# Attention output of 30 chunks: split into two half-precision planes and transposed by DMA

## The chip, the cores and the metric

The kernel runs on one core of a Trainium2 chip. The metric is the device time of one launch in microseconds (us), of which the median of several runs counts. The engines are named as in the profile: PE is TensorE, PEld its weight loads, DVE VectorE, ACT ScalarE, POOL GpSimd, SP SyncE, which here only issues DMAs.

## What is computed

The input `x` is 4 images of 256 channels, 128 x 128, in float32. Cut to what matters:

```python
out = bilinear_resize(x, 64, 64)
out = relu(bn(conv1x1(out, conv1_w)))                 # a: 256 channels, N = 4096 positions
q, k, v = conv1x1(a, q_w, q_b), conv1x1(a, k_w, k_b), conv1x1(a, v_w, v_b)   # q, k: 32 channels
attn = softmax(einsum('bdi,bdj->bij', q, k))
out = gamma * einsum('bcj,bij->bci', v, attn) + a
out = bn(conv1x1(relu(bn(out)), conv2_w))
return relu(bilinear_resize(out, 128, 128) + x)
```

## The kernel before

**Batches, chunks and steps.** The four images are worked through as batches b = 0 to 3. A batch begins with a change-over (`enter`): conv1, the queries, keys and values, and the first row maxima. Then come 8 blocks (`blk`), one for each chunk of 512 queries, n = 0 to 7; g = 8b + n numbers the chunks of all batches, 32 in all. A block has 32 steps t, one for each 128 keys. In step t TensorE multiplies the probabilities of those keys, split into a high half `ph` and a low half `pl` in float16, with the values `vh` and `vl` (L1310 to L1312, twelve matmuls into four banks `acc`), computes the energies for step t + 3 (L1176, bank `et`, two buffers), and up to two matmuls for the maxima of the next chunk (L1164). ACT makes exponentials of the energies (L493, L494), DVE subtracts to get `pl` (L808). TensorE may write the energies of a step only when DVE is done with the low part of two steps earlier, since `et` has two buffers.

**After the last step of a chunk** the four banks are divided by the row sums into `osb` (ACT L650 for three, DVE L1001 for the fourth): 128 queries per partition block, 256 channels along the free dimension, float32. The next block then works on this output, beside its own steps: in steps 1 and 5 (`T_OT`) TensorE transposes the two channel halves into the bank `wrk` (`out_transposes`, L1189, four 128 x 128 transposes each); in steps 2 and 6 DVE adds `gamma` times the result to `a` into `hbuf` (`residual`, L819); in steps 4 to 10 ACT applies batch norm and relu, once into `hh` in float16 (`high_h`, L508) and once into `hbuf` (`relu_h`, L514); in steps 18 and 19 DVE forms the low half `hl` (`low_h`, L825); in steps 21 and 23 TensorE runs conv2 (L1199 to L1201) and ACT takes its result into `win` (`bn3`, L533). For the last chunk of a batch this work stands in the change-over of the next one.

**Pieces.** The output image leaves in pieces of 8 rows by 128 channels, four per block. For each, POOL interpolates (`up_piece`, L388 to L405, from `win` into `y2` and `ct`, two buffers each), SP has loaded the shortcut from `x` into `xres` (L317, four buffers), DVE adds in four instructions (`add_piece`, L899 and L902) at the steps of `T_ADD`, and ACT stores. DVE's first add of piece j waits for POOL's whole piece j; the first adds of pieces 0 to 3 stand at steps 1, 7, 13 and 21, in the last block of a batch at 4, 14, 22 and 29. Between them POOL also reduces the next batch's image, four pieces per block (`down_piece`, L368 to L378), which SP loads into `xin` (L334, two buffers). POOL's order in a block is: up piece 0, down piece 0, up piece 1, down piece 1, and so on. The last batch has no next image.

**Queues.** Every engine has its program in an order written out by hand; waits are on semaphores, and an instruction behind a waiting one waits too. SP's order in a block is: image load 0, shortcut load 0, image load 1, shortcut load 1, and so on; image load i waits until POOL has reduced piece i - 2.

```python
            def enter(b):
                pass
...
                for j in range(PIECES):
                    if not (isinstance(b, int) and b == B - 1):
...
                        sp.dma_start(xin[:, j % 2], dram_rows(x, b + 1, j % 2, (n * 2 + j // 2) * DR, DR)).then_inc(
                            xin_ld[j % 2], 16)
                    if j in ups:
                        load_shortcut(j, *ups[j])
```

## Time and profile before

| | us |
|---|---|
| median of 3 runs | 2334.91 |
| the three runs | 2334.65, 2334.91, 2338.2 |
| profiled execution, span from first to last instruction | 2333.4 |
| PE busy in it | 2260.8 |
| DVE busy in it | 1829.5 |
| ACT busy in it | 1761.8 |
| POOL busy in it | 1720.7 |

The profile is of one execution of its own; its time is known as the span, which leaves out what lies before the first and after the last instruction. Busy times are sums over the span of work that overlaps. Matmuls are drawn with the length of their pipeline, so how long one occupies TensorE is read from start to start.

### The profile page before, as it was taken

What the parts mean: (1) busy time and instruction counts of PE and PEld (TensorE: products, weight loads), DVE (VectorE), ACT (ScalarE), POOL (GpSimd) and SP (SyncE); (2) the same over time, 40 slices, a digit from 0 to 9 for tenths busy, and PEclk for the clock granted to TensorE, in tenths of its full rate; (3) what the DMA queues carried; (4) which work ended last, traced back from release to release, by engine and by line L of the source; (5) the groups of instructions that cost most, each with busy time, mean ns of one, the idle gap of its engine ahead of it and who ended that gap; (6) DMA issues with size and microseconds to landing.
All of it is one profiled execution on the core that took longest, in us unless ns stands there. A gap on an engine that the chain in (4) does not pass through costs nothing.

```text
span 2333.4 us, 48794 instructions
## 1 busy us (share of the span) xinstructions
PE 2260.8 (97%) x16126; PEld 1650.5 (71%) x16126; DVE 1829.5 (78%) x3390; ACT 1761.8 (76%) x3389; POOL 1720.7 (74%) x1610
## 2 busy tenths in 40 slices
PE   5879999999999999999999999999999999999998
PEld 2457777777567777777847777777765777777774
DVE  7676688887668888888657888888866788888888
ACT  5568888888657888888756888888865788888874
POOL 7994459998369999999728999999945454444465
PEclk8999999999999999999999999999999999999999
DMA  6312113332102332233301233323310212222422
GB/s 205 119 55 65 37 54 108 108 107 92 55 26 102 109 107 95 105 108 108 109 1 59 105 109 108 108 99 108 109 55 1 71 66 65 71 72 72 153 91 99
DMA packets 59275, 204.13 MB, mean 87 GB/s; under 512 B 8752, under 2 KB 9840, under 8 KB 59120
## 3 DMA queue, kind: packets, MB, share of 16 engines
q1 hardware_dynamic: 41696, 138.93, 18.4%
q10 hardware_dynamic: 17424, 63.45, 6.8%
q8 instruction: 59, 0.97, 0.2%
q14 instruction: 96, 0.79, 0.1%
HBM read 135.24 MB, written 67.11 MB: 87 GB/s over the span
## 4 chain that ended last, share of the span: by engine, by line
PE 85%; DVE 5%; ACT 3%; issue 1%; DVEq 0%; ACTq 0%
PE acc L1310 19%; PE acc L1312 19%; PE acc L1311 19%; PE et L1176 9%; PE emx L1164 5%; PE acc L1229 3%; PE wrk L1164 3%; PE acc L1221 2%; PE wrk L1199 1%; PE wrk L1201 1%; PE wrk L1200 1%; PE wrk L1189 1%; DVE qs L912 1%; DVE ks L912 1%; ACT qs L573 1%
## 5 line engine op out<-in xcount | busy, mean ns | idle before, releaser
L1310 PE MATMUL acc<-vh,ph 128*128 128x257 f16 x4096 | 1120.2, 273 | 1.8 <-DVE vl L929 1.1
L1312 PE MATMUL acc<-vh,pl 128*128 128x257 f16 x4096 | 1116.2, 272 | 0.0
L1311 PE MATMUL acc<-vl,ph 128*128 128x256 f16 x4096 | 1110.8, 271 | 0.0
L493 ACT ACTIVATE ph<-et 128x512 f16<-128x512 f32 x1024 | 611.2, 597 | 275.7 <-PE et L1176 269.2
L808 DVE TENSOR_TENSOR pl<-et,ph 128x512 f16<-128x512 f32 x1024 | 702.0, 686 | 141.1 <-ACT et L494 138.1
L494 ACT ACTIVATE et<-et 128x512 f32<-128x512 f32 x1024 | 606.7, 592 | 0.0
L1311 PEld LDWEIGHTS acc<-vl,ph 128*128 128x128 f16 x4096 | 401.0, 98 | 263.9
L1310 PEld LDWEIGHTS acc<-vh,ph 128*128 128x128 f16 x4096 | 400.7, 98 | 63.6 <-DVE vl L929 2.2
L1312 PEld LDWEIGHTS acc<-vh,pl 128*128 128x128 f16 x4096 | 395.3, 97 | 56.3
L405 POOL TENSOR_TENSOR ct<-cd,uw 128x512 f32<-128x512 f32 x246 | 344.5, 1421 | 90.7 <-DVE xres L902 84.1
L1176 PE MATMUL et<-qs,ks 98*128 (+1 forms) x1024 | 389.8, 381 | 8.7 <-DVE pl L808 8.6
L502 ACT ACTIVATE above<-emx 128x512 f32<-128x512 f32 x448 | 266.2, 594 | 50.6 <-PE emx L1164 33.4
L787 DVE CUSTOM_DVE_ANT_0 above<-wrk,above 128x512 f32<-128x512 f32 x308 | 211.3, 686 | 66.6 <-PE wrk L1164 63.4
L398 POOL TENSOR_TENSOR y<-win,rt 128x512 f32<-128x512 f32 x123 | 170.6, 1387 | 104.6 <-DVE xres L899 97.4
L388 POOL TENSOR_TENSOR rd<-win 128x320 f32<-128x320 f32 x123 | 127.7, 1039 | 159.5 <-ACT win L533 159.3
L899 DVE TENSOR_TENSOR xres<-xres,y 128x512 f32<-128x512 f32 x242 | 236.0, 976 | 0.0
L902 DVE CUSTOM_DVE_ANT_0 xres<-xres,ct 128x512 f32<-128x512 f32 x242 | 224.5, 930 | 0.0
L787 DVE CUSTOM_DVE_ANT_0 above<-emx,above 128x512 f32<-128x512 f32 x140 | 96.8, 692 | 122.3 <-PE emx L1164 120.7
L393 POOL TENSOR_TENSOR rt<-rd,uw 128x256 f32<-128x256 f32 x246 | 169.1, 708 | 9.6
L1164 PE MATMUL emx<-kd,qm 96*128 96x512 f16 x448 | 170.6, 381 | 1.0 <-DVE mx L787 1.0
L368 POOL TENSOR_TENSOR xin<-xin 128x512 f32<-128x512 f32 x110 | 149.7, 1361 | 14.0 <-DMA xin<-in_x 12.5
L372 POOL TENSOR_TENSOR xin<-xin 128x512 f32<-128x512 f32 x110 | 151.9, 1381 | 8.6
(190 smaller groups left out, 2826.3 us busy)
## 6 DMA issues: line engine op xcount, KB each, us to landing
xres<-in_x SPq DMA_DIRECT2D x139, 512.0 KB, 4.6
out<-xres ACTq DMA_DIRECT2D x121, 512.0 KB, 2.6
xin<-in_x SPq DMA_DIRECT2D x110, 512.0 KB, 3.7
xr<-in_x SPq DMA_DIRECT2D x7, 512.0 KB, 7.6
out<-xr SPq DMA_DIRECT2D x6, 512.0 KB, 2.6
out<-xr SPq DMA_DIRECT2D x2, 256.0 KB, 2.1
osb<-in_L_conv_conv_w SPq DMA_DIRECT2D x1, 256.0 KB, 7.8
osb<-in_L_conv_v_w SPq DMA_DIRECT2D x1, 256.0 KB, 7.8
```

Of the source, the lines that this page charges most:

```text
L405: last = ops.tensor_tensor(ct_[:, :, :, parity], cd_[:, :, parity:parity + S], wt, ALU.mult)
L493: ops.activation(ph[:, t % 4, :], et[t % 2][:, :], ACT.Exp)
L494: ops.activation(et[t % 2][:, :], et[t % 2][:, :], ACT.Exp).then_inc(p_rdy, 1)
L502: ops.activation(above[:, p % 2, :], (emx, wrk)[MAX_BANK[u]][:, :], ACT.Relu).then_inc(above_rdy, 1)
L787: ops.tensor_tensor_reduce(above[:, p % 2, :], (emx, wrk)[MAX_BANK[u]][:, :], above[:, p % 2, :], 1.0, LOWEST, ALU.add, ALU.max, mx[:, p % ...
L808: ops.tensor_tensor(pl[:, t % 4, :], et[t % 2][:, :], ph[:, t % 4, :], ALU.subtract).then_inc(pl_rdy, 1)
L899: ops.tensor_tensor(xs4, xs4, y2[:, rs].unsqueeze(3).broadcast_to([P, UR // 2, S, 2]), ALU.add).then_inc(up_v, 1)
L1164: mm(bank[:, :], qm[:, it * P:(it + 1) * P], keys, start=True, stop=True).then_inc(emx_rdy if taken else above_in, 1)
L1176: mm(et[t % 2][:, :], ks[0:3 * D + 2, t * P:(t + 1) * P], qs[0:3 * D + 2, bass.ds(n * IB, IB)], start=True, stop=True).then_inc(et_rdy, 1)
L1310: mm(acc[it][:, 0:C + 1], ph[:, tt % 4, pt], vh[:, tt, 0:C + 1], start=tt == 0, stop=False)
L1311: mm(acc[it][:, 0:C], ph[:, tt % 4, pt], vl[:, tt, :], start=False, stop=False)
L1312: last = mm(acc[it][:, 0:C + 1], pl[:, tt % 4, pt], vh[:, tt, 0:C + 1], start=False, stop=tt == JT - 1)
```

## The change

The output of chunks 0 to 29 is no longer transposed by TensorE. ACT copies `osb` in float16 into a high plane, DVE subtracts to get a low plane (both lie in `hbuf`, 512 float32 per half being 1024 float16), and SP issues one transposing DMA for each plane, into `hh` and `hl`. DVE then adds `gamma` times the high plane to `a`, and `gamma` times the low plane to that, in four instructions instead of two. ACT's relu steps move to later steps. In the change-over the same work is placed between conv1 and the maxima. The last two chunks keep the old way.

```diff
+        def out_part(plane):
+            return hbuf[:, plane, :].bitcast(F16)
+        def by_half(t):
+            return t.rearrange("p (h i c) -> p i h c", h=CH, i=IT)
+        out_by_half = osb[:].rearrange("p i (h c) -> p i h c", h=CH)
+        def turned_by_dma(g):
+            return g < NB * B - 1
...
+            def turn(g):
+                at_least(sp, cv_rdy, g * 2 - 2)
+                for plane, (part_rdy, dst) in enumerate(((out_high, hh), (out_low, hl))):
+                    sp.wait_ge(part_rdy, g)
+                    sp.dma_start_transpose(dst[:].rearrange("p h (i c) -> p (h i) c", c=P), out_part(plane)).then_inc(turned, 16)
+
             def enter(b):
-                pass
+                if b:
+                    turn(b * NB)
...
                     if j in ups:
                         load_shortcut(j, *ups[j])
+                    if j == 0 and c > 0 and turned_by_dma(b * NB + n):
+                        turn(b * NB + n)
...
+            def split_high(g):
+                act.wait_ge(acc_out, g * (IT - 1))
+                act.wait_ge(acc_out_v, g)
+                at_least(act, hl_rdy, g * 2 - 2)
+                ops.activation(by_half(out_part(0)), out_by_half, ACT.Copy).then_inc(out_high, 1)
...
-                        if i == 1 and not is_first(b):
+                        if i == 5 and not is_first(b):
...
+                    if c > 0 and t == T_SPLIT_HIGH and turned_by_dma(g):
+                        split_high(g)
+                    if c > 0 and t in t_high:
+                        high_h(g - 1, t_high.index(t))
...
+            def split_low(g):
+                dve.wait_ge(out_high, g)
+                ops.tensor_tensor(by_half(out_part(1)), out_by_half, by_half(out_part(0)), ALU.subtract).then_inc(out_low, 1)
+
+            def turned_residual(chunk, n, half, part):
+                dve.wait_ge(turned, 32 * (chunk + 1))
+                if part == 0:
+                    ops.scalar_tensor_tensor(hbuf[:, half, :], hh[:, half, :], vg[:, 3:4], a[:, half, n * IB:(n + 1) * IB], ALU.mult,
+                                             ALU.add).then_inc(res_part, 1)
+                else:
+                    dve.wait_ge(res_part, chunk * 2 + (half + 1))
+                    ops.scalar_tensor_tensor(hbuf[:, half, :], hl[:, half, :], vg[:, 3:4], hbuf[:, half, :], ALU.mult,
+                                             ALU.add).then_inc(ot_done, 1)
...
-                    if c > 0 and t in (T_OT[0] + 1, T_OT[1] + 1):
+                    if is_last(b, c) and t in (T_OT[0] + 1, T_OT[1] + 1):
                         residual(g - 1, n - 1, T_OT.index(t - 1))
+                    if c > 0 and turned_by_dma(g):
+                        if t == T_SPLIT_LOW:
+                            split_low(g)
+                        if t in T_RESIDUAL:
+                            turned_residual(g - 1, n - 1, *divmod(T_RESIDUAL.index(t), 2))
...
             def leave(b):
                 if b < B - 1:
-                    for half in range(2):
-                        residual(b * NB + (NB - 1), NB - 1, half)
+                    split_low(b * NB + NB)
...
-                            if i < 2 and not is_first(b):
-                                out_transposes(b * NB, i)
...
-                            if u == FIRST_IN_WRK:
-                                at_least(pe, ot_done, g * 2)
...
-                    if c > 0 and t in T_OT:
+                    if is_last(b, c) and t in T_OT:
                         out_transposes(g, T_OT.index(t))
...
     if vector:
+        at = seq.index(("qk", 1))
+        seq[at:at] = [("residual", i) for i in range(4)]
...
-T_HIGH = (4, 8)
-T_RELU = (6, 10)
+T_SPLIT_HIGH, T_SPLIT_LOW = 1, 2
+T_RESIDUAL = (6, 9, 12, 15)
+T_HIGH = (10, 16)
+T_RELU = (11, 17)
+T_HIGH_LAST = (4, 8)
```

## Rows read from the trace of the kernel before

**Rows 1.** The page: busy time by engine, and the chain that ended last.
```profile
PE 2260.8 (97%) x16126; PEld 1650.5 (71%) x16126; DVE 1829.5 (78%) x3390; ACT 1761.8 (76%) x3389; POOL 1720.7 (74%) x1610
...
PE 85%; DVE 5%; ACT 3%; issue 1%; DVEq 0%; ACTq 0%
```

**Rows 2.** Windows of one block: busy us by engine, clock, DMA share, GB/s.
```profile
560.60:612.70 52.10, 52.10 (x432) 42.03 (x430) 34.79 (x54) 38.51 (x73) 32.65 (x31) 1.00 0.29 102
1058.22:1118.37 60.15, 60.15 (x474) 45.75 (x473) 50.55 (x95) 49.63 (x94) 57.33 (x53) 1.00 0.29 105
1995.90:2056.10 60.20, 60.20 (x475) 45.66 (x473) 49.36 (x96) 49.64 (x94) 28.40 (x28) 1.00 0.21 70
```
The engines stand in the order PE, PEld, DVE, ACT, POOL. The windows are batch 0's last block, n = 6 of batch 1, and n = 2 of batch 3.

**Rows 3.** Timeline of PE in block n = 6: start, length, instruction.
```profile
1057.81 0.27 PE L1310 MATMUL acc<-vh,ph 128*128 128x257 f16 x1
...
1061.11 0.60 PE L1189 MATMUL wrk<-ident,osb 128*128 128x128 f32 x4
1061.55 0.27 PE L1310 MATMUL acc<-vh,ph 128*128 128x257 f16 x1
...
1086.49 0.38 PE L1176 MATMUL et<-qs,ks 98*128 x1
```

**Rows 4.** Groups by line and shape: count, busy us, mean ns, idle before.
```profile
L819 DVE SCALAR_TENSOR_TENSOR hbuf<-wrk,vg,a 128x512 f32<-128x512 f32 x63 | 46.8, 743 | 8.8 <-PE wrk L1189 8.8
...
L922 DVE SCALAR_TENSOR_TENSOR vl<-xr,vg,vh 128x1024 f16<-128x1024 f32 x8 | 11.3, 1418 | 0.0
...
L587 ACT ACTIVATE vh<-xr,vg 128x1024 f16<-128x1024 f32 x8 | 8.7, 1135 | 4.8 <-issue 4.8
```

**Rows 5.** The instructions of line L899: ns at least, median, at most.
```profile
L899 DVE TENSOR_TENSOR xres<-xres,y x242: 674/935/1799, 299.5 to 2296.8; 128x512 f32<-128x512 f32 x121
```

**Rows 6.** Timeline of ACT in the same block, step 1.
```profile
1060.43 0.60 ACT L502 ACTIVATE above<-emx 128x512 f32<-128x512 f32 x1
1060.98 0.60 ACT L493 ACTIVATE ph<-et 128x512 f16<-128x512 f32 x1
```

**Rows 7.** Timeline of DVE in the same block; in brackets idle time and releaser.
```profile
1063.84 0.74 DVE L819 SCALAR_TENSOR_TENSOR hbuf<-wrk,vg,a 128x512 f32<-128x512 f32 x1
...
1071.31 0.74 DVE L819 SCALAR_TENSOR_TENSOR hbuf<-wrk,vg,a 128x512 f32<-128x512 f32 x1
...
1083.18 1.06 DVE L899 TENSOR_TENSOR xres<-xres,y 128x512 f32<-128x512 f32 x1
1084.60 0.69 DVE L787 CUSTOM_DVE_ANT_0 above<-wrk,above 128x512 f32<-128x512 f32 x1 [0.36 <-PE wrk L1164]
...
1085.22 0.69 DVE L808 TENSOR_TENSOR pl<-et,ph 128x512 f16<-128x512 f32 x1
...
1100.84 0.69 DVE L787 CUSTOM_DVE_ANT_0 above<-emx,above 128x512 f32<-128x512 f32 x1 [1.75 <-PE emx L1164]
```

**Rows 8.** Timeline of POOL: the first instruction of each image piece.
```profile
1059.04 1.31 POOL L368 TENSOR_TENSOR xin<-xin 128x512 f32<-128x512 f32 x1
...
1074.52 1.26 POOL L368 TENSOR_TENSOR xin<-xin 128x512 f32<-128x512 f32 x1
...
1089.40 1.72 POOL L368 TENSOR_TENSOR xin<-xin 128x512 f32<-128x512 f32 x1
...
1105.57 1.27 POOL L368 TENSOR_TENSOR xin<-xin 128x512 f32<-128x512 f32 x1
```

**Rows 9.** Timeline of SP: the load of image piece 1 for block n = 6.
```profile
1036.90 0.33 SPq L334 DMA_DIRECT2D xin<-in_x  x1
```

**Rows 10.** DMA issues: count, KB each, median us from issue to landing.
```profile
xres<-in_x SPq DMA_DIRECT2D x139, 512.0 KB, 4.6
...
xin<-in_x SPq DMA_DIRECT2D x110, 512.0 KB, 3.7
...
out<-xr SPq DMA_DIRECT2D x2, 256.0 KB, 2.1
osb<-in_L_conv_conv_w SPq DMA_DIRECT2D x1, 256.0 KB, 7.8
```

More of the change, by code:

```diff
@@ L144, in attention_block_kernel @@
         ot_rdy, ot_done, h_rdy = sem("ot_rdy"), sem("ot_done"), sem("h_rdy")
+        out_high, out_low, turned, res_part = sem("out_high"), sem("out_low"), sem("turned"), sem("res_part")
         h_fixed, h_fixed_rdy, h_fixed_sum, w2_rdy = (sem(n) for n in ("h_fixed", "h_fixed_rdy", "h_fixed_sum", "w2_rdy"))
@@ L629, in blk @@
                 before = [before[j] for j in before if j >= len(store_steps(g - 1))]
+                t_high = T_HIGH_LAST if is_last(b, c) else T_HIGH
                 for t in range(JT):
-                    if c > 0 and t in T_HIGH:
-                        high_h(g - 1, T_HIGH.index(t))
+                    if c > 0 and t == T_SPLIT_HIGH and turned_by_dma(g):
+                        split_high(g)
+                    if c > 0 and t in t_high:
+                        high_h(g - 1, t_high.index(t))
                     t_relu = T_RELU_LAST if is_last(b, c) else T_RELU
@@ L658, in leave @@
             def leave(b):
-                pass
+                if b < B - 1:
+                    split_high(b * NB + NB)
             walk(enter, blk, leave)
@@ L812, in copy_queries @@
                 ops.tensor_copy(qm[:, :], qs[0:3 * D, bass.ds(n * IB, IB)]).then_inc(qm_rdy, 1)
+            def split_low(g):
[10 more added lines that the diff above has]
+                                             ALU.add).then_inc(ot_done, 1)
             def residual(chunk, n, half):
-                dve.wait_ge(ot_rdy, chunk * 2 + (half + 1))
-                at_least(dve, cv_rdy, chunk * 2)
+                dve.wait_ge(ot_rdy, (chunk - (NB * B - 2)) * 2 + (half + 1))
+                dve.wait_ge(cv_rdy, chunk * 2)
                 bank = wrk if chunk < NB * B - 1 else last_bank(half)
@@ L964, in enter @@
                         shift_rows(b * NB, 0)
+                    elif kind == "residual":
+                        turned_residual(b * NB - 1, NB - 1, *divmod(i, 2))
                     elif kind == "energies" and i < 2:
@@ L1184, in out_transposes @@
                 if not half:
-                    at_least(pe, y_rdy, g * 2 - 2)
+                    pe.wait_ge(y_rdy, g * 2 - 2)
                 if half and bank is wrk:
@@ L1256, in enter @@
                         pe.wait_ge(amax_rdy, b + 1)
-                        at_least(pe, ot_done, b * (2 * NB))
+                        if not is_first(b):
+                            pe.wait_ge(y_rdy, b * (2 * NB) - 2)
                         for h in range(CH):
```

## The prediction

> **What bounds the kernel now.** Four views, in this order. First the page's busy shares and its chain [rows 1]: TensorE is busy 97% of the span and makes up 85% of the chain that ended last. Then the windows by block [rows 2], where a block is one chunk of 512 queries: in an inner block TensorE is busy for the whole 60.15 us, at granted clock 1.00, so whatever is taken from TensorE there shortens the block, as long as nobody else needs 60 us. But GpSimd (POOL) is busy 57.33 us in the same block of the second batch, VectorE (DVE) 50.55, ScalarE (ACT) 49.63. In the fourth batch, which prepares no next image, POOL falls to 28.40. Third, the TensorE timeline at one block's start [rows 3]; this block (batch 1, n = 6) starts at 1057.81, which I call B. Fourth, the same block on the other queues [rows 6 to 9]. There POOL works piece after piece without a gap, and SP loads for it far ahead.
>
> **What is removed.** The four transposes of one half start at 1061.11 and the next matmul at 1061.55 [rows 3]: 0.44 us of TensorE. Two halves make 0.88 us per chunk, 30 chunks 26.4 us. That is the most the edit can give: 2308.5. On DVE, the two old residuals go: 0.74 each [rows 4], about 0.66 from start to start.
>
> **What is added on ACT and DVE.** The high plane is one ACT copy of 128x1024. The nearest row is L587, the same shape: 1.13 us [rows 4]. It is inserted at step 1 ahead of L502, which stood at 1060.43 [rows 6], so it ends near B+3.75 and pushes that step's exponentials from 1060.98 to about 1062.1; these end near 1063.2, just when DVE wants them. So it is hidden, once. The low plane is one DVE subtraction of 128x1024 from SBUF; the nearest row is L922, mean 1.42 [rows 4]. It takes the place of the first old residual, at 1063.84 or B+6.0 [rows 7], and ends at B+7.45. The four new residuals read two SBUF operands each. L899 is the nearest: 0.67 at best, median 0.94, 1.80 at worst [rows 5], since POOL works beside it. I take 0.85 from start to start, and 0.6 as the floor. One stands at step 6, where an old one stood; those at 9, 12 and 15 are new. DVE gains 1.4 + 4 x 0.85 - 1.3 = 3.5 us, to 54 of 59.3. That fits on average, but between 1083.18 and 1100.84 DVE idles 0.36 and then 1.75 only at the end [rows 7].
>
> ScalarE's relu steps are only moved, from steps 4 to 10 to steps 10 to 17, each right behind the residual that it needs. The cover is ACT's 10 us of idle time per block [rows 2]; if a residual comes late, ACT waits in front of its exponentials. I cost it at nothing beyond the stall below. conv2 keeps its steps.
>
> **What is added on SP, and what waits behind it.** Here lies the cost. SP's loop over the four pieces of a block now issues, behind piece 0, both transposes, and waits for the low plane of *this* block before the second. Behind that waiting instruction stand the image loads and shortcut loads of pieces 1 to 3. Before, the load of piece 1 for this block went out at 1036.90 [rows 9], 20.9 us before the block began, and POOL used it from 1059.04, B+1.2 [rows 8]. Now it cannot go out before B+7.45. What is late next, in order:
>
> 1. The low transpose is issued at about B+7.5. Its price is not in the trace. The nearest rows are transfers of 256 KB: 2.1 us for a store, 7.8 us for loads in the crowded start [rows 10]. I take the lower, because at this point of the run the rings carry little (DMA share 0.29 [rows 2]).
> 2. The image load behind it needs 3.7 us from issue to landing [rows 10]: B+11.5 if the transpose costs the queue nothing, B+13.6 with 2.1 us in front. I take B+12.5.
> 3. POOL reduces piece 1 and interpolates piece 2. The four such rounds of a block fill 60.15, so 15.0 on average; three of them are 15.5, 14.9 and 16.2 [rows 8], which leaves 13.6 for the fourth. Piece 2 is ready at B+27.5 (25.1 with the shortest round and the earliest landing, 29.8 with the longest and the latest).
> 4. DVE adds piece 2 at step 13. It stood at 1083.18 [rows 7], and with 0.88 saved on TensorE it comes at B+24.5. DVE waits 3.0 us (0.6 to 5.3).
> 5. DVE is in order, and behind this add stand the low parts of the probabilities, for which TensorE waits. Reserve: the one at 1085.22 takes 0.60 from start to start and so ended 0.67 before the energies at 1086.49 that need it [rows 3, 7], and DVE had idled 0.36 ahead of it: 1.0 us. The residual at step 15 then adds 0.85 with no gap left to take it. TensorE stalls 3.0 + 0.85 - 1.0 = 2.85 us (0.45 to 5.2).
>
> Net per such block +2.85 - 0.88 = +2.0 us (-0.4 to +4.3). The blocks concerned add piece 2 at step 13 and load an image: n = 3 to 6 of batch 0, n = 1 to 6 of batches 1 and 2, 16 blocks: +32 us. The transposed data themselves are wanted at step 6, 1071.31 [rows 7], now B+12.6; with the low plane landing by B+10 to B+12 no wait follows. The shortcut of piece 1 lands at about B+13 (4.6 us [rows 10]) for step 7, within the reserve.
>
> **The other blocks.** Two blocks of batch 0 without such adds give the whole 0.88: -1.8. Six of batch 3, where POOL is free [rows 2], give 0.6 each, as the three new residuals eat part of the reserve: -3.6. The last blocks of three batches (52.10 us, DVE busy 34.79 [rows 2]) give 0.88: -2.6. At the three batch changes TensorE saves 0.88 and DVE gets residuals between conv1's results; I take nothing (2 either way each). Sum: +32 - 8 = +24. The profiled execution's span is 2333.4, 1.5 under the median of the runs, so I add to the median: 2334.9 + 24 = 2359 us.
>
> **Rivals.**
>
> *The hold is hidden, and the kernel is faster.* If the image load lands at B+11.5, POOL makes the short round and the residuals run at 0.6, DVE waits 0.6 and TensorE stalls 0.2: -0.7 in the 16 blocks, -11 in all, and -8 elsewhere, so 2316; with no stall anywhere 2308.5. It decides for faster when piece 2 is ready before about B+25.7. For it: TensorE has no idle time in a block, so each microsecond saved shows. Against it: POOL has under 3 us of slack in 60 [rows 2]. 0.20.
>
> *DVE and POOL are the bound by themselves, with loads in time.* Three more two-operand SBUF instructions in DVE's full stretch cost 3 x 0.85 - 0.36 - 0.67 = 1.5 us, less 0.88: +0.6 x 16 = +10, less 8: 2337. If POOL is slowed as well (the 18 units of 512 that DVE now reads from two SBUF operands stretch POOL's four rounds from an estimated 4 x 13.6 to 60.15, 0.32 each; six are added), it needs 62.1 per block: +1.9 x 16 - 8 = +22, 2357. It is told from the forecast by POOL's not waiting for a load. 0.10.
>
> *The transposes are slow.* If each plane takes 7.8 us and the second follows the first, the high plane (issued at B+3.7) lands at B+11.5, the low one at B+19.3. DVE then waits at step 6 from B+12.6; beyond 1 us of reserve that is 5.7 in each of 27 blocks. The image lands at B+23.0, piece 2 is ready at B+38.0, DVE comes to it at B+31.2: 6.8 more, and 0.85. So +12.5 x 16 + 4.8 x 11 = +253: 2588. It decides from a low plane that takes over 6 us. No transpose by DMA is in this trace, so nothing excludes it; 256 KB at 2.1 us speaks against it. 0.13.
> The Trainium skill speaks for this rival on one page: "VectorE: DVE Perf Modes", section "The three transpose paths", gives 390 ns for a 128x128 transpose on TensorE and 1309 ns by DMA, and advises TensorE if the result may land in PSUM. Eight such squares per plane one after another would be 10.5 us, an estimate from that page, and the time would lie above this rival's. On TensorE the trace has four in 0.44 us [rows 3]. Against that, the page "DMA: Bandwidth & Descriptors", section "Latency and other measured facts", has 261 GB/s for a transposing DMA, which would be an estimated 1.0 us per plane; by that page this rival would have hardly any chance, and the forecast's sum would stand. No row here decides between the two.
>
> **Numbers.** The forecast has 0.57: SP's hold makes POOL late, and DVE and TensorE pay; its own range is 2320 to 2400. Of it, 0.05 falls in no change and 0.04 in faster, by its lower end. With the rivals (of the second, 0.04 in no change): faster by over 0.2% (4.7 us, about what a measurement here can tell) 0.24, within 0.2% 0.09, slower 0.67. The range leaves out the best of the first rival and most of the slow transposes: 2318 to 2420.
>
> **What would show it.** Right: SP's image load of piece 1 goes out 7.5 to 9 us after each block's start; POOL waits for it (about 10 us in the first block of a batch, less after); DVE waits at step 13 for POOL's piece; TensorE waits for the low parts; inner blocks of batches 1 and 2 take about 62.2 us, those of batch 3 about 59.6. Wrong: blocks of 59.3 in all batches, or a wait of DVE at step 6 for the transposes, or a load that lands before POOL asks for it. What would upset it most is a transpose that holds SP or the rings longer than a plain transfer, or POOL rounds shorter than 13.6 us once it is out of step with DVE.

## The result, and the profile after

The changed kernel takes 2441.95 us (median of five runs, 2439.19 to 2443.32) against 2334.91: a ratio of 1.0454, 95% interval 1.0442 to 1.0467, or 107 us. The forecast was 2359, range 2318 to 2420: the sign held, the time lies above the range. The mechanism that the forecast names is in the trace, at the step it names, but the experiments find only a little over half of the loss in it. The change as a whole costs four and a half times what the sum gave it.

The page of the changed kernel, against [rows 1] and [rows 10]: busy time by engine, packets, chain, transfers.

```profile
PE 2282.5 (94%) x15886; PEld 1610.0 (66%) x15886; DVE 1960.9 (80%) x3480; ACT 1772.7 (73%) x3419; POOL 1751.0 (72%) x1610
...
DMA packets 122637, 219.88 MB, mean 90 GB/s; under 512 B 72112, under 2 KB 73200, under 8 KB 122480
...
PE 56%; DVE 13%; POOL 10%; issue 8%; ACT 5%; DMA 3%; SPq 1%; ACTq 0%; DVEq 0%; POOLq 0%
...
xin<-in_x SPq DMA_DIRECT2D x110, 512.0 KB, 4.0
...
hh<-hbuf SPq DMA_TRANSPOSE x30, 2.7
hl<-hbuf SPq DMA_TRANSPOSE x30, 2.7
```

TensorE's share of the chain falls from 85% to 56%; DVE and POOL take 23%. A transposing DMA lands 2.7 us after its issue (median). DVE has gained 131 us of busy time for 90 more instructions.

The blocks say where the time is. Lengths are read from the start of one chunk's last write of `osb` to the next chunk's:

| block, us | before | after |
|---|---|---|
| inner blocks that prepare an image and add piece 2 at step 13 (16) | 60.15 | 65.3 to 66.8, mean 66.3 |
| batch 0, n = 1 and 2 | 60.15, 60.15 | 60.1, 61.2 |
| batch 3, n = 1 to 6 | 60.2 (n = 6: 61.1) | 61.05 (n = 6: 61.9) |
| last block of batches 0 to 2 | 52.1 | 52.7 |
| change-overs | 144.9, 147.4, 144.5 | 145.1, 148.4, 144.7 |

The 16 blocks hold 98 of the 107 us. I call them A blocks from here; the six of batch 3 give 5, the rest 4.

The windows of an A block (batch 1, n = 5) and of a block of batch 3, columns as in [rows 2]:

```profile
1047.00:1113.50 66.50, 61.40 (x469) 43.87 (x467) 56.86 (x99) 50.05 (x95) 57.39 (x53) 1.00 0.30 103
2098.10:2159.10 61.00, 60.19 (x466) 44.21 (x465) 51.54 (x98) 49.68 (x95) 30.59 (x28) 1.00 0.23 78
```

The clock is 1.00 in both. DVE has the same instructions in both blocks (the first window, 5.5 us longer, takes in one of the next), but is drawn 5.3 us longer in the first, in which POOL works 57 us and not 31. Before, the two blocks were 50.55 and 49.36 [rows 2].

TensorE's granted clock is not 1.00 everywhere. In eight of the 16 A blocks, and in no block of the kernel before, it stands at 0.50 (1.2 GHz) for 3.4 us, beginning within 0.8 us after a wait of TensorE of 2.85 us. In batch 1, n = 4, the wait and the window behind it (columns as in [rows 2]) read:

```profile
1012.42 0.42 PE L1234 MATMUL et<-qs,ks 98*128 x1 [2.85 <-DVE pl L844]
...
1012.60:1016.10 3.50, 3.50 (x16) 2.13 (x15) 3.50 (x6) 1.43 (x3) 3.27 (x4) 0.51 0.01 2
```

The eight A blocks with such a stretch take 66.2 us on average, the eight without 66.3. The lower clock follows the stall and does not make the loss.

The A block n = 5 again, on the queues. TensorE begins it at 1046.56, which is B here (1057.81 in [rows 3]). SP, against [rows 9]:

```profile
1050.09 1.25 SPq L339 DMA_TRANSPOSE hh<-hbuf  x1
1054.64 1.23 SPq L339 DMA_TRANSPOSE hl<-hbuf  x1
1055.92 0.58 SPq L357 DMA_DIRECT2D xin<-in_x  x1
```

The load of image piece 1, which used to go out 20.9 us before the block, goes out at B+9.4, behind both transposes. POOL, against [rows 8]; in brackets what it waited for:

```profile
1059.82 1.27 POOL L393 TENSOR_TENSOR xin<-xin 128x512 f32<-128x512 f32 x1 [6.29 <-DMA xin<-in_x]
...
1075.66 1.25 POOL L393 TENSOR_TENSOR xin<-xin 128x512 f32<-128x512 f32 x1
```

POOL waits 6.29 us and starts piece 1 at B+13.3; its round takes 15.8. DVE, against [rows 7]:

```profile
1052.26 2.35 DVE L853 TENSOR_TENSOR hbuf<-osb,hbuf 128x1024 f16<-128x1024 f32 x1
...
1060.02 1.61 DVE L859 SCALAR_TENSOR_TENSOR hbuf<-hh,vg,a 128x512 f32<-128x512 f16 x1
...
1072.04 1.25 DVE L859 SCALAR_TENSOR_TENSOR hbuf<-hh,vg,a 128x512 f32<-128x512 f16 x1
1073.21 0.68 DVE L844 TENSOR_TENSOR pl<-et,ph 128x512 f16<-128x512 f32 x1
1075.72 1.74 DVE L951 TENSOR_TENSOR xres<-xres,y 128x512 f32<-128x512 f32 x1 [1.84 <-POOL ct L430]
...
1078.60 1.66 DVE L951 TENSOR_TENSOR xres<-xres,y 128x512 f32<-128x512 f32 x1
```

The add of piece 2 waits 1.84 for POOL and starts at B+29.2. It then starts 0.06 us after POOL's next round and takes 1.74 where it took 1.06; the second add takes 1.66 where it took 1.21. TensorE in the same block: all the energies for which it waited.

```profile
1055.36 0.39 PE L1234 MATMUL et<-qs,ks 98*128 x1 [0.56 <-DVE pl L844]
...
1074.03 0.39 PE L1234 MATMUL et<-qs,ks 98*128 x1 [0.18 <-DVE pl L844]
...
1078.82 0.39 PE L1234 MATMUL et<-qs,ks 98*128 x1 [2.86 <-DVE pl L844]
...
1085.30 0.39 PE L1234 MATMUL et<-qs,ks 98*128 x1 [0.50 <-DVE pl L844]
...
1092.35 0.39 PE L1234 MATMUL et<-qs,ks 98*128 x1 [0.65 <-DVE pl L844]
```

The wait of 2.86 is the one foreseen. The four others, 1.89 together, stand ahead of it and behind it: DVE is late in the whole block. Before, TensorE had no such wait in a block. The five make 4.75 of the 7.0 by which the block exceeds 59.27 (60.15 less the 0.88 of transposes). Gaps of under 0.15 us, for which the trace names no releaser, add 0.35; the other 1.9 shows in no gap of the trace, which draws matmuls with the length of their pipeline.

The waits over the whole execution (engine, line, releaser: total, times, longest):

```profile
POOL xin L393 <- DMA xin<-in_x: 221.6, 24, 45.7
...
PE et L1234 <- DVE pl L844: 86.7, 97, 2.9
...
ACT hh L540 <- DVE hbuf L863: 64.0, 54, 2.0
...
DVE xres L951 <- POOL ct L430: 29.4, 16, 1.8
```

DVE waits for POOL's piece exactly 16 times. ACT waits for the new residuals, 1.2 us on average.

### The profile page after: what moved, and what is told of

It reads as the page before. It is cut to its first block, busy times and chain, and to the rows that moved or that the text cites. A ratio compares the mean times of both kernels' runs of the same rounds, so it can differ in the third digit from the quotient of the medians.

```text
span 2440.2 us, 48357 instructions
## 1 busy us (share of the span) xinstructions
PE 2282.5 (94%) x15886; PEld 1610.0 (66%) x15886; DVE 1960.9 (80%) x3480; ACT 1772.7 (73%) x3419; POOL 1751.0 (72%) x1610
## 2 busy tenths in 40 slices
DMA packets 122637, 219.88 MB, mean 90 GB/s; under 512 B 72112, under 2 KB 73200, under 8 KB 122480
## 4 chain that ended last, share of the span: by engine, by line
PE 56%; DVE 13%; POOL 10%; issue 8%; ACT 5%; DMA 3%; SPq 1%; ACTq 0%; DVEq 0%; POOLq 0%
PE acc L1367 11%; PE acc L1369 11%; PE acc L1368 11%; PE et L1234 6%; PE acc L1287 3%; DVE pl L844 3%; PE emx L1222 3%; DMA xin<-in_x 3%; POOL ct L430 2%; PE acc L1279 2%; DVE above L823 1%; DVE hbuf L853 1%; DVE xres L951 1%; PE wrk L1222 1%; ACT et L519 1%
## 5 line engine op out<-in xcount | busy, mean ns | idle before, releaser
L844 DVE TENSOR_TENSOR pl<-et,ph 128x512 f16<-128x512 f32 x1024 | 699.5, 685 | 149.7 <-ACT et L519 144.7
L1367 PEld LDWEIGHTS acc<-vh,ph 128*128 128x128 f16 x4096 | 401.9, 98 | 62.6 <-DVE vl L981 2.2
L393 POOL TENSOR_TENSOR xin<-xin 128x512 f32<-128x512 f32 x110 | 152.7, 1389 | 223.1 <-DMA xin<-in_x 221.6
L951 DVE TENSOR_TENSOR xres<-xres,y 128x512 f32<-128x512 f32 x242 | 247.6, 1024 | 29.6 <-POOL ct L430 29.4
L954 DVE CUSTOM_DVE_ANT_0 xres<-xres,ct 128x512 f32<-128x512 f32 x242 | 203.7, 844 | 0.0
L1234 PEld LDWEIGHTS et<-qs,ks 98*128 98x128 f16 x1024 | 99.4, 97 | 152.3 <-issue 121.7
L413 POOL TENSOR_TENSOR rd<-win 128x320 f32<-128x320 f32 x123 | 139.0, 1130 | 81.6 <-ACT win L565 81.4
L418 POOL TENSOR_TENSOR rt<-rd,uw 128x256 f32<-128x256 f32 x246 | 159.5, 669 | 9.6
```

What stands on the lines that cost most here:

```text
L844: ops.tensor_tensor(pl[:, t % 4, :], et[t % 2][:, :], ph[:, t % 4, :], ALU.subtract).then_inc(pl_rdy, 1)
L951: ops.tensor_tensor(xs4, xs4, y2[:, rs].unsqueeze(3).broadcast_to([P, UR // 2, S, 2]), ALU.add).then_inc(up_v, 1)
L1234: mm(et[t % 2][:, :], ks[0:3 * D + 2, t * P:(t + 1) * P], qs[0:3 * D + 2, bass.ds(n * IB, IB)], start=True, stop=True).then_inc(et_rdy, 1)
L1367: mm(acc[it][:, 0:C + 1], ph[:, tt % 4, pt], vh[:, tt, 0:C + 1], start=tt == 0, stop=False)
```

## The experiments

Times are medians, ratios stand against the kernel before on the same chip (2335.1 to 2336.6). Block lengths are read as above. Two theories stood at the start. A: SP's hold (SP stands at the transposes, and the loads behind them wait) is the cost. B: the work added on DVE and ACT is the cost, and the hold only shows beside it.

### 1. The transposes issued late, and the hold alone

The changed kernel with both transposes behind the loads of piece 2:

```diff
-                    if j == 0 and c > 0 and turned_by_dma(b * NB + n):
+                    if j == 2 and c > 0 and turned_by_dma(b * NB + n):
                         turn(b * NB + n)
```

> The changed kernel with SP's two transposes moved behind the loads of piece 2 (j == 2 in place of j == 0), so that the image loads of pieces 1 and 2 are no longer held. Theory A (the hold on SP is most of the loss): POOL no longer waits for the load of piece 1, DVE no longer waits at step 13, inner blocks of batches 1 and 2 fall from 66.5 us to 60 to 61, time 2340 to 2355. Theory B (the added DVE instructions and ACT's wait for the residuals are most of it): only DVE's wait of 1.8 us per block goes, blocks of 64 to 65, time 2400 to 2415.

Measured: 2381.7 (1.0200, 1.0183 to 1.0217). A blocks 62.3 to 63.0, mean 62.4, batch 3 still 61.05, last blocks 52.4. Neither theory alone: 60 us go with the hold, 47 stay without it.

The kernel before, with only a hold put in SP at that place, until the first old residual (about B+6.7):

```diff
                     if j in ups:
                         load_shortcut(j, *ups[j])
+                    if j == 0 and c > 0 and b * NB + n < NB * B - 1:
+                        sp.wait_ge(ot_done, (b * NB + n) * 2 - 1)
```

> The kernel before with nothing but a wait on SP, behind the shortcut load of piece 0, for the first residual of the block (step 2, about 6.8 us into the block): the hold alone, with TensorE transposing as before. Theory A: 16 blocks of 63 or more, time 2380 or more. Theory B: the load lands near 10.6 us into the block, piece 2 is ready near 25.6, just when DVE comes to it at 25.4, so at most 1 us per block: 2335 to 2351.

Measured: 2356.86 (1.0091, 1.0074 to 1.0108), between what the two theories foresaw. A blocks 61.4, batch 3 60.2, last blocks 52.4 to 52.7. So this hold alone costs 1.2 us per A block, the rest of the change alone, its saving included, 2.3 (62.4 on average, less 60.15), both together 6.1. That is more than the sum, but the two holds are not the same: here the load of piece 1 goes out at B+6.8, in the changed kernel at B+9.4. So it is not shown that the two causes cost more together than each by itself. The window of an inner block of this kernel, columns as in [rows 2]:

```profile
1008.00:1069.40 61.40, 61.00 (x475) 45.40 (x474) 53.79 (x95) 49.73 (x94) 56.06 (x53) 1.00 0.29 103
```

POOL's first two image rounds in it:

```profile
1018.58 1.27 POOL L370 TENSOR_TENSOR xin<-xin 128x512 f32<-128x512 f32 x1 [2.52 <-DMA xin<-in_x]
...
1033.61 1.27 POOL L370 TENSOR_TENSOR xin<-xin 128x512 f32<-128x512 f32 x1
```

And DVE's first add of piece 2:

```profile
1033.68 1.74 DVE L901 TENSOR_TENSOR xres<-xres,y 128x512 f32<-128x512 f32 x1 [0.32 <-POOL ct L407]
```

No instruction was added to DVE here, and yet it is busy 53.79 and not 50.55 [rows 2]. The hold moves POOL's round so that DVE's add, waiting for the end of one piece, starts right as POOL begins the next. Of the 3.2 us that DVE is busy longer, the two adds of piece 2 make 1.1 and the two instructions that form the low half `hl` 1.4.

### 2. One load ahead, and the add of piece 2 later

Two kernels pin the 60 us to one place. In the first, only the load of piece 1 goes ahead of the transposes; all else is the changed kernel:

```diff
+                    if j == 1 and c > 0 and turned_by_dma(b * NB + n):
+                        turn(b * NB + n)
                     if j in ups:
                         load_shortcut(j, *ups[j])
-                    if j == 0 and c > 0 and turned_by_dma(b * NB + n):
-                        turn(b * NB + n)
```

> The changed kernel with only the image load of piece 1 put ahead of the two transposes on SP; the shortcut of piece 1 and all of pieces 2 and 3 stay behind them. If this one load is what the hold costs: as with the transposes behind piece 2, blocks near 62.3, time 2376 to 2388. If the shortcut of piece 1 or the loads of piece 2 matter too: above 2395.

Measured: 2380.25 (1.0193, 1.0177 to 1.0208), the time of experiment 1. That single load is the whole 60 us; the shortcut behind it may wait.

In the second, the hold stays and DVE comes to piece 2 later:

```diff
-T_ADD = ((1, 3, 4, 5), (7, 8, 10, 11), (13, 14, 16, 17), (21, 22, 23, 27))
+T_ADD = ((1, 3, 4, 5), (7, 8, 10, 11), (16, 17, 18, 20), (21, 22, 23, 27))
```

> The changed kernel, hold and all, with DVE's four adds of piece 2 at steps 16, 17, 18 and 20 in place of 13, 14, 16 and 17. If the chain from the low plane through SP, the image load and POOL's round to the add at step 13 sets the 66.5 us of the inner blocks, the later add takes DVE's wait away: 62.5 to 64.5, time 2378 to 2412. If DVE's and ACT's added work set them: 66 to 67, time 2435 to 2450.

Measured: 2416.78 (1.0342, 1.0327 to 1.0358), again between the two cases. A blocks 63.0 to 65.1, mean 64.4. DVE's waits for POOL are all but gone (3.0 us in the whole execution, against 29.4). That gives 1.8 us per A block, as much as the wait took. Some 2.0 us per block of the hold's cost (64.4 against the 62.4 of experiment 1) remain without that wait.

### 3. The relu steps one step later

Behind experiment 1's kernel:

```diff
-T_HIGH = (10, 16)
-T_RELU = (11, 17)
+T_HIGH = (11, 17)
+T_RELU = (12, 18)
```

> The first kernel of this set with ACT's relu steps one step later (11, 17 and 12, 18), so that ACT no longer waits for DVE's residual in front of its exponentials. If that wait (64 us in all in the changed kernel, some 2 us per block) is part of the loss: 25 to 45 us below the first kernel of this set. If DVE's load by itself decides: within 10 us of it.

Measured: 2359.52 (1.0101, 1.0084 to 1.0118), 22 us less, between the two cases. Batch 3 goes from 61.05 to 59.65, the first inner blocks of batches 1 and 2 from 62.5 to 60.8, the first two A blocks of batch 0 from 62.4 and 62.75 to 59.8 and 61.15, last blocks to 51.7; later A blocks stay at 62.35.

The same two lines changed in the changed kernel, hold kept:

> The changed kernel with nothing but ACT's relu steps one step later; SP's hold stays. If ACT's wait for the residuals is a cost of its own, beside the hold: inner blocks of batches 1 and 2 go from 66.5 to 64 to 65.3, those of batch 3 from 61.05 to 59.7, time 2405 to 2425. If the load chain alone sets them: 66 us, and the time falls by batch 3 alone, to 2428 to 2434.

Measured: 2434.82 (1.0424, 1.0407 to 1.0442). Batch 3 again 59.6, A blocks 64.4 to 67.5, mean 66.2. The relu steps therefore cost 1.4 us in blocks where nothing slower sets the end, and without the hold nothing in the A blocks once these have settled at 62.35. With the hold this run can't tell: TensorE idles 3.4 us in one piece where it idled 2.85, and its granted clock is at 0.50 for longer. The two A blocks at 1.00 throughout take 64.4 and 65.2, ten with 3.4 us at 0.50 take 66.1 on average, four with 6.8 us take 67.2. The later relu steps may save a microsecond there that the lower clock takes back; two blocks are too few to show it.

In the changed kernel's batch 3 the mechanism is plain to read. ACT:

```profile
2117.21 0.81 ACT L540 ACTIVATE hh<-hbuf,h_par 128x512 f16<-128x512 f32 x1 [1.15 <-DVE hbuf L863]
2117.93 0.58 ACT L527 ACTIVATE above<-emx 128x512 f32<-128x512 f32 x1
2118.41 0.58 ACT L518 ACTIVATE ph<-et 128x512 f16<-128x512 f32 x1
```

DVE at the same time:

```profile
2116.14 1.03 DVE L863 SCALAR_TENSOR_TENSOR hbuf<-hl,vg,hbuf 128x512 f32<-128x512 f16 x1
```

ACT stands 1.15 us in front of its exponentials until DVE's residual is done.

### 4. What keeps the A blocks at 62.35

With the hold gone and the relu steps later, batch 3 takes 59.65, close to the 59.27 that TensorE alone would need. The A blocks take 2.7 more, and what they have more is POOL's image reduction. The window of an A block of experiment 3's first kernel:

```profile
1008.70:1071.10 62.40, 60.74 (x468) 44.01 (x465) 56.64 (x99) 50.50 (x95) 59.56 (x53) 1.00 0.33 110
```

The energies for which TensorE waited in it:

```profile
1017.17 0.39 PE L1234 MATMUL et<-qs,ks 98*128 x1 [0.62 <-DVE pl L844]
...
1028.93 0.39 PE L1234 MATMUL et<-qs,ks 98*128 x1 [0.19 <-DVE pl L844]
...
1050.48 0.39 PE L1234 MATMUL et<-qs,ks 98*128 x1 [0.48 <-DVE pl L844]
```

POOL waits for nothing in this block and DVE not for POOL. POOL's instructions and 2.83 us of gaps of under 0.15 us fill the block from end to end, as they did before (57.37 and 2.82 in 60.15). Yet DVE comes to each of the four pieces 6.9 us or more after POOL has finished it; for the closest of them:

```profile
1041.71 2.88 POOL L430 TENSOR_TENSOR ct<-cd,uw 128x512 f32<-128x512 f32 x2
...
1051.46 0.91 DVE L951 TENSOR_TENSOR xres<-xres,y 128x512 f32<-128x512 f32 x1
```

Either POOL's own work sets the block, in a way that shows in no wait, or DVE is stretched by it. The cost is not in every block that has this work: the first A block of batch 0 takes 59.8, in which POOL still waits 3.6 us for DVE to free its buffers. The first cut takes one of POOL's operations away; it leaves out most of the row weighting of the image:

```diff
-            ops.tensor_tensor(odd, odd, rw, ALU.mult).then_inc(s, 1)
+            ops.tensor_tensor(odd[:, 0:1, 0:16], odd[:, 0:1, 0:16], rw[:, 0:1, 0:16], ALU.mult).then_inc(s, 1)
```

> The kernel with later transposes on SP and later relu steps, in which one of POOL's six instructions per image piece (the row weights, 1.04 to 1.37 us each, four per block) is cut to one row of 16 columns. It leaves most of the row weighting of the reduced image out of the result. If POOL's speed and its contention with DVE set the 62.4 us of the inner blocks of batches 0 to 2: these blocks fall to 59.6 to 60.2, time 2312 to 2328. If DVE's own added work sets them: they stay above 61.5, time 2345 or more.

Measured: 2349.12 (1.0056, 1.0039 to 1.0072). A blocks 61.3, between the two cases. POOL, busy 53.98, now waits 4.7 us per block for DVE to free its buffers: it is not the bound here, and the block still takes 1.7 more than in batch 3.

The kernel before with six more additions on DVE per inner block, each with two SBUF operands, whose result nothing uses:

```diff
...
+                    if c > 0 and more and t in (24, 25, 27, 28, 29, 30):
+                        at_least(dve, extra, added[0])
+                        ops.tensor_tensor(hbuf[:, 0, :], hbuf[:, 1, :], a[:, 0, 0:IB], ALU.add).then_inc(extra, 1)
...
```

> The kernel before, with six more DVE instructions of 128x512 on two SBUF operands in each inner block, at steps 24, 25 and 27 to 30, where DVE has idle time; their result is not used. If POOL's round, stretched by such instructions, is a bound of its own, as the second rival had it: inner blocks of batches 0 to 2 go from 60.15 to about 62.1, those of batch 3 stay, time 2360 to 2370. If such instructions cost only where DVE has no idle time: blocks within 0.3 us, time 2334 to 2341.

Measured: 2398.23 (1.0262, 1.0244 to 1.0279). A blocks 62.6 to 63.8, but batch 3 61.4 too (its last inner block 66.2). The steps that I had chosen as idle are not idle, so this run decides little: added work costs more beside POOL (2.5 to 3.6) than without it (1.2).

The last pair cuts the whole image reduction in the blocks to one row of 16 columns; it leaves that reduction out. The instructions stay in number and order, the loads too:

```diff
...
+            if cut:
+                even, odd, rw = (v[:, 0:1, 0:16] for v in (even, odd, rw))
+                cols, cw, tmp, dst = cols[:, 0:1, 0:8], cw[:, 0:1, 0:8], tmp[:, 0:1, 0:8], dst[:, 0:1, 0:8]
...
```

First in experiment 3's kernel without the hold:

> The kernel with the transposes behind piece 2 and the later relu steps, with all six instructions of POOL's reduction of the next image cut to one row of 16 columns in the blocks of batches 0 to 2. It leaves most of that reduction out, so batches 1 to 3 work on other numbers. If POOL's work beside DVE (port contention that lengthens DVE's two-operand instructions) is what inner blocks of batches 0 to 2 lose against batch 3 (62.35 against 59.65): 59.6 to 60 us, and DVE's busy time per block falls from 56.6 to 51 to 52; time 2305 to 2320. If DVE's added instructions set the 62.35 by themselves: above 61.5.

Measured: 2318.21 (0.9925, 0.9909 to 0.9942). Second, in the changed kernel with its hold and its relu steps:

> The changed kernel, hold and all, with the same cut of POOL's reduction (left out as said for the run before). If the hold costs only by way of POOL's round and of POOL's work beside DVE: piece 2 is ready before DVE comes to it, no wait at step 13, inner blocks as in batch 3 of the changed kernel, 61.0 to 61.5 us; time 2335 to 2350. If the hold costs by the shortcut loads or the transposes as well: above 62.5.

Measured: 2340.26 (1.0018, 1.0008 to 1.0027); A blocks 60.0 to 60.6, less than the 61.0 to 61.5 expected. The windows of an A block and a block of batch 3, without the hold:

```profile
1044.80:1104.50 59.70, 59.54 (x467) 44.67 (x465) 50.62 (x99) 50.20 (x95) 38.08 (x53) 1.00 0.36 115
2099.50:2159.20 59.70, 59.59 (x467) 44.65 (x465) 50.60 (x100) 50.21 (x95) 31.68 (x28) 1.00 0.25 79
```

The same with the hold:

```profile
1053.40:1113.40 60.00, 59.76 (x466) 44.23 (x465) 51.18 (x98) 49.68 (x95) 39.51 (x52) 1.00 0.34 114
2119.00:2180.00 61.00, 60.19 (x466) 44.23 (x464) 51.52 (x99) 49.69 (x95) 30.58 (x28) 1.00 0.23 78
```

Without POOL's reduction, DVE with all its new instructions is busy 50.62, as much as the kernel before had with POOL beside it. With the hold, POOL still waits for the load, and longer (waits of the same A block: total, times, longest):

```profile
POOL xin L396 <- DMA xin<-in_x: 15.3, 1, 15.3
```

Fifteen microseconds of waiting cost the A blocks at most 0.5 on average (60.1 against 59.7), since the two kernels also differ in the relu steps; of the 22 us between them 9 lie in batch 3, which has no image load to hold. So the hold by itself costs next to nothing: it acts through POOL's round and POOL's work beside DVE. Which of these two it is, the pair can't tell, as the cut shortens both. DVE's groups over the whole execution (count, busy us, mean ns), first of the changed kernel:

```profile
L951 DVE TENSOR_TENSOR xres<-xres,y 128x512 f32<-128x512 f32 x242 | 247.6, 1024 | 29.6 <-POOL ct L430 29.4 <-DMA xres<-in_x 0.2
...
L853 DVE TENSOR_TENSOR hbuf<-osb,hbuf 128x1024 f16<-128x1024 f32 x30 | 51.3, 1710 | 0.0
```

And the same two (lines 954 and 856 there) without POOL's reduction and without the hold:

```profile
L954 DVE TENSOR_TENSOR xres<-xres,y 128x512 f32<-128x512 f32 x242 | 195.1, 808 | 0.0
...
L856 DVE TENSOR_TENSOR hbuf<-osb,hbuf 128x1024 f16<-128x1024 f32 x30 | 36.5, 1216 | 0.0
```

The low plane takes 1.22 us with POOL's reduction cut and 1.71 on average beside it, the adds 0.81 and 1.02.

### 5. Looking for a faster version

Only the high plane, transposed late: one transpose, two residuals at steps 6 and 12, no subtraction on DVE. It leaves the low plane out:

```diff
-                for plane, (part_rdy, dst) in enumerate(((out_high, hh), (out_low, hl))):
+                for plane, (part_rdy, dst) in enumerate(((out_high, hh),)):
...
-                        if t == T_SPLIT_LOW:
-                            split_low(g)
...
```

> The first kernel of this set without the low plane: no subtraction on DVE at step 2, one transpose per chunk, one residual per half at steps 6 and 12. It leaves the low plane of the attention output out of the result. Theory A: no more than 10 us below the first kernel of this set. Theory B (DVE's added load decides): blocks near 59.5 to 60, time 2315 to 2335, that is 70 us or more below the first if that one stands at 2400.

Measured: 2326.65 (0.9964, 0.9952 to 0.9977), 8 us less than the kernel before and 55 less than experiment 1's first kernel. A blocks are 60.15, batch 3 59.75. So with the loads in time the low plane costs 2.3 us per A block (62.4 against 60.15). With the later relu steps, also without the low plane:

> The kernel without the low plane (2326.7) with ACT's relu steps one step later. It leaves the low plane out of the result. Blocks of batch 3 from 59.75 to 59.4, the others as they are at 60.15 if POOL sets them: 2318 to 2325.

Measured: 2329.81 (0.9973, 0.9962 to 0.9983), no gain over the one above, where 2318 to 2325 was expected; with fewer residuals the relu steps no longer stand in anyone's way.

Both planes, transposes late and relu steps later, but only in the last blocks of batches 0 to 2 and in batch 3's inner blocks; the A blocks and the change-overs keep TensorE's transposes:

```diff
-            return g < NB * B - 1
+            return g in TURNED
...
+TURNED = (7, 15, 23, 25, 26, 27, 28, 29, 30)
...
```

> A version in full precision: transposes by DMA, behind piece 2 and with the later relu steps, in nine blocks alone, n = 1 to 6 of batch 3 and the last blocks of batches 0 to 2; all other chunks as before. The gains per block seen there (0.58 and 0.4 us) add up to 4.7 us: 2329 to 2332.

Measured: 2336.32 (1.0004, 0.9995 to 1.0014), no change, where 2329 to 2332 was expected. Batch 3 takes 59.6 to 60.4, the last blocks 52.7 to 53.4, more than before. No version here that computes the whole output is faster than the kernel before.

## Why the prediction was right about the hold and wrong about the cost

**The removal.** Nearly all of the 0.88 us per chunk shows where DVE has least to do: 59.33 against 60.15 in batch 0, n = 1, of experiment 3's first kernel. In batch 3 with the relu steps moved it is 0.57 (59.63), in A blocks without POOL's reduction 0.49 (59.66).

**The transposes.** 2.7 us each, inside the bounds of 2.1 and 7.8. DVE never waits for them at step 6, so the third rival is out. The Trainium skill, "VectorE: DVE Perf Modes", section "The three transpose paths", has 1309 ns for a 128x128 square by DMA; eight squares in a row, an estimated 10.5 us, are not what the trace shows: the whole plane of eight lands in 2.7. The low plane was expected to be ready at B+7.45 and was at B+8.05; issuing the transpose holds SP 1.23 us, which the step bounded at nothing to 2.1.

**The load and POOL's round.** Forecast: load landed B+12.5, round 15.0, piece 2 ready B+27.5. (The rows give B+11.2 to B+13.3 for the landing, 7.5 + 3.7 with 0 to 2.1; the forecast has 0.3 more.) Measured: POOL starts at B+13.3, round 15.8, piece 2 ready B+29.1. Each within its bounds, all on the late side. Experiment 2 shows that this one load is the whole of the hold's cost.

**DVE at step 13 and TensorE's stall.** Forecast 3.0 of waiting and 2.85 of stall; measured 1.84 and 2.86. That the stall fits is luck, as its parts do not: DVE itself came to the add at B+27.3, not B+24.5, so it waited less, and the add then took 0.7 longer than before.

**The step that failed** is DVE's load: "DVE gains 1.4 + 4 x 0.85 - 1.3 = 3.5 us, to 54 of 59.3. That fits on average". So it got no price beyond one residual of 0.85, set against a reserve of 1.0. Experiment 1 shows its price: with the hold gone, A blocks take 62.4 and not 59.27, 3.2 us each or some 50 us in 16 blocks. The hold costs 3.8 per block where the sum had 2.85, 16 us more, and the other blocks make 17 (below). Together these are the 83 us by which the forecast was short: the net of +2.0 per A block was +6.1.

In the A block shown DVE is busy 6.1 us more than in the one before, not 3.5. The split takes 2.35 and the four residuals 1.61, 0.75, 1.25 and 0.74, less the 1.48 of the old two: 5.2. The rest is work that was already there. The two instructions that form `hl` read before (block n = 6 of batch 1):

```profile
1093.92 0.68 DVE L825 TENSOR_TENSOR hl<-hbuf,hh 128x512 f16<-128x512 f32 x1
...
1095.73 0.70 DVE L825 TENSOR_TENSOR hl<-hbuf,hh 128x512 f16<-128x512 f32 x1
```

Now they take 1.7 us more, while other instructions give back about 0.7:

```profile
1087.39 1.25 DVE L877 TENSOR_TENSOR hl<-hbuf,hh 128x512 f16<-128x512 f32 x1
...
1089.78 1.83 DVE L877 TENSOR_TENSOR hl<-hbuf,hh 128x512 f16<-128x512 f32 x1
```

The forecast gave DVE a single late place with 1.0 us of reserve; in the trace DVE is late from the split on, and TensorE waits for it at five places, not one.

**What POOL does to DVE** was in the forecast as a single number, 0.85 per residual, from an instruction that lived in the old order. Cutting POOL's reduction brings DVE from 56.64 to 50.62 in the same program. The Trainium skill, "SBUF — State Buffer", section "Who interferes with whom", says that a DVE instruction with two SBUF inputs contends with a GpSimd instruction that reads SBUF, and one with at most one, outside the two-port modes, does not. The trace agrees in its sizes: L853, L859 and L951 stretch from 1.21, 0.74 and 0.67 to 2.37, 1.85 and 1.80, while the low parts and the maxima, which read one operand from PSUM, never take more than 0.69. The old residual, which read the transposed output from PSUM, took 0.74 to 0.75 in all 63 cases; its successor reads it from SBUF. No run here shows the port itself.

**The relu steps** are a second term that was put at nothing ("I cost it at nothing beyond the stall below"). They cost 1.4 us per block where nothing slower sets the end, 22 us in all without the hold (experiment 3). The cover, ACT's 10 us of idle time, was there; but the wait stands in front of exponentials that DVE and TensorE need, and idle time elsewhere in the block doesn't cover that.

**The other blocks.** Forecast -8, measured +9: batch 3 +0.85 each, last blocks +0.55 each, the rest at the change-overs and in batch 0, all with the relu steps as they were. With those moved, batch 3 gives -0.57, the forecast's -0.6; the last blocks fall to 51.7 only with the hold gone too, and stay at 52.5 to 52.8 with it.

**The rivals.** The first (hidden) is out. The second named DVE and POOL as the bound and gave 60.75 to 62.05 per block, 2337 to 2357; without the hold the A blocks take 62.4. So its size, which I gave 0.10, is close for the half of the loss that the hold leaves. Its stated reason, that POOL needs 62.1, is not decided: POOL does fill 62.35 without a wait, but no engine waits for it. With part of its work cut and POOL waiting for DVE, 61.3 remain, and 59.7 when the reduction is gone. The "under 3 us of slack" that I gave POOL was none: they are the gaps between its instructions, and POOL waits for nothing in that block. What the forecast missed is that the hold and this rival do not exclude each other; each costs 3 to 4 us in the same block.

What stays open: which of DVE's instructions meets which of POOL's in a given block, whether POOL's round or DVE's stretched work sets the 62.35, and how much of the hold's 3.8, against 1.2 in the kernel before, comes from its being 2.6 us longer. The runs show that POOL's reduction is needed for it, that DVE's wait for piece 2 is about 1.8 of the 3.8, and that the remaining 2.0 come without that wait. Nor is it settled why the unmoved relu steps cost 1.4 in batch 3 but leave the A blocks at 60.1 once POOL's reduction is cut.

## What to carry to other kernels

An engine that fits "on average" beside another one has to be priced with both running: an instruction's mean from the old order is not its price in the new one, and a shift in phase alone (experiment 1's second kernel, no instruction added) can cost DVE 3 us per block. Put an issue that waits for this block's work behind every load that could go ahead; here one load in front of two transposes was worth 60 us. And two causes that can act in the same block should be added up before one is called a rival of the other.

## What the runs showed of the hardware

- A transposing DMA of a 128x1024 float16 plane holds SP for 1.24 us at issue (median of 60), where a load of the image holds it 0.33. The 60 of them add 15.75 MB and 63,362 packets (122,637 against 59,275), nearly all under 512 bytes, and the loads beside them hardly notice: the median of `xin` goes from 3.7 to 4.0 us.
- An fp32 add of 128x512 on DVE with both operands in SBUF takes 0.67 at best and 1.80 at worst in one execution, and 1.74 when it starts 0.06 us behind an instruction of POOL. Cutting POOL's reduction in experiment 3's first kernel lowers DVE's busy time in a block by 6.0 us with every instruction of DVE unchanged.
- Waiting 15.3 us for a load cost POOL's consumers nothing once POOL's own work was short: the length of a wait on an engine says little until one asks who stands behind it.
- TensorE's granted clock fell to 0.50 for 3.4 us right behind waits of 2.85 us in eight of 16 equal blocks and cost them nothing that shows (66.2 against 66.3); in the kernel of experiment 3 that keeps the hold, ten such blocks had 3.4 us at 0.50 and took 66.1 on average, four had 6.8 us and took 67.2.
